# Key chunks 2 and 3 ahead of values 0 and 1, and the experts' outputs in feature halves

## The chip, the cores and the metric

The kernel runs on all 8 cores of one Trainium2 chip, one batch element per core, with no exchange between them. The metric is the device time of the slowest core in microseconds (us). Engines are called by their names or by the profile's short ones: TensorE (PE; PEld are its weight loads), VectorE (DVE), ScalarE (ACT), GpSimd (POOL) and SyncE (SP), whose queue issues most transfers.

## The reference, cut to what matters

Two layers, each a gated cross-attention and a gated feed-forward part, on x of 56 tokens by 256 features per core:

```python
x = x + tanh(g_xattn[0]) * L0_xattn(layernorm(x), ctx)      # 16 query heads, 4 key/value heads of 128, 1500 context tokens
x = x + tanh(g_ffn[0])   * L0_ffn(layernorm(x))             # ternary weights, Hadamard transform
x = x + tanh(g_xattn[1]) * L1_xattn(layernorm(x), ctx)      # 16 heads of 16, clipped scores, own layer norm
x = x + tanh(g_ffn[1])   * L1_ffn(layernorm(x))             # mixture of experts
# in L0_xattn
k = rmsnorm((ctx @ Wk + bk).reshape(1500, 4, 128)); v = ctx @ Wv + bv
# in L1_ffn: 32 routed experts (the best 6 of a token count) and 2 shared ones, 176 hidden features each
out = sum_e gate[:, e] * (relu(x @ w1[e] + b1[e]) @ w2[e] + b2[e])
```

## The kernel before, in words

All five engines run programs written out by hand; semaphores alone set who waits for whom, and every engine takes its own list in order. So an instruction that waits holds up whatever stands behind it in its list.

**Context projections (start).** The 1500 context tokens are 12 chunks of 125. A product of full precision is made of three single-pass ones: context and weights are split into a high part (a cast, `chi`, `whi`) and the rest (`clo`, `wlo`, VectorE), and TensorE adds hi*hi, hi*lo and lo*hi. Context arrives in pieces of two chunks, piece 0 in two halves on ScalarE's queue, the rest on SP's. Weights for keys (`w_raw` 0 and 1) and values (2 and 3) are four loads on SP's queue. `two chunks at once` (L768) makes keys 0 and 1 into PSUM banks 0 and 1 and then values 0 and 1 into banks 2 and 3. After that a loop over c = 2..11 makes keys c (`project(0, c)`, L704), turns normalised keys c - 3 into columns (`keys_to_columns`, L716) and makes the values of `VALUES_AT[c]`. Each key chunk goes PSUM -> VectorE adds the bias (`bias_keys`, L1160) -> ScalarE squares (L545) -> VectorE sums (L1177) -> GpSimd takes the root and scales (L459, L462) -> TensorE transposes -> ScalarE casts (`keys_high`, L517) and VectorE takes the rest (`keys_low`). Key tokens lie in 3 slots, so the bias of chunk c (c of 3 or more) waits for the transposes of chunk c - 3. Values go from PSUM to SBUF by ScalarE (`values_out`, L536), and `project(1, c)` waits until the values two chunks before it are copied (`v_copied`).

**Attention of layer 1.** Per chunk: scores (`scores1`, L988), exponential on ScalarE (L659), clipping on VectorE (L1420), product with values (`values1_product`, L1002). Scores run two chunks ahead of products; three score banks rotate. The last chunk is done in two halves. Then VectorE scales the result (`o1`, L1426) and TensorE multiplies it with the output weights (`delta`, L1012), 128 columns per half of the features, the halves on partitions 0 to 63 and 64 to 127.

**Experts (end).** `hidden(b)` (L1057) makes six blocks of hidden features of 17 experts on each partition half; VectorE adds the bias, clips and gates. `hidden_to_columns(n)` (L1068) transposes four tiles, ScalarE copies them (L674), `outputs(n)` (L1082) multiplies with the second weights. One partition half holds one half of the experts, each with all 256 features; `residual` (L1287) adds both to x in two dependent steps, and one transfer stores x.

`keep_clock` issues products on constants that nobody reads, where TensorE would otherwise have none: `WARM` of them first, three around the first key chunks, `KEEP` after `delta`. A product with 32-bit operands on both sides shows as two records in the profile.

```python
WARM, SLOTS = 10, 3
VALUES_AT = {3: (2,), 4: (3,), 5: (4,), 6: (5,), 8: (6,), 9: (7,), 10: (8,)}
```

Of the kernel before, what the change touches and what calls it, by code (L numbers as in the profile page):

```python
# [41 lines left out]
VALUES_AT = {3: (2,), 4: (3,), 5: (4,), 6: (5,), 8: (6,), 9: (7,), 10: (8,)}  # L42
# [31 lines left out]
WARM = 10  # L74
# [4 lines left out]
H_BANKS = (0, 1, 2, 6)  # L79
# [39 lines left out]
def flamingo_program(nc, a, out):  # L119
    with ExitStack() as ctx:  # L120
# [49 lines left out]
        for b in range(NB):  # L170
# [91 lines left out]
        rs, rs2 = (sb(n, [P, 1]) for n in ("rs", "rs_squared"))  # L262
        st2, mv2 = sb("split_stats", [P, 12]), sb("split_mv", [P, 2])
# [29 lines left out]
         xt_copied, w_hi, w_lo, wl_split, c_hi, c_lo, bk_spread, bk_ready, k_done, v_done, k_biased, v_copied, k_squared, k_summed, kr_ready, k_scaled,  # L293
         kt_done, kt_hi, kt_lo) = (sem(n) for n in (
            "dve_chain", "pool_chain", "act_chain", "mhalf_set", "ones_set", "oT_set", "var_ready", "rstd_ready",
            "xn_ready", "xT_done", "xT_copied", "w_hi", "w_lo", "w1kv_lo_ready", "ctx_hi", "ctx_lo", "bk_spread", "bk_ready", "k_done", "v_done", "k_biased",
# [43 lines left out]
        def _(sp):  # L340
# [94 lines left out]
            sp.wait_ge(x_ready, 2)  # L435
            sp.dma_start(out, x[:S, :]).then_inc(stored, 16)
            sp.wait_ge(stored, 16)
# [50 lines left out]
        def _(act):  # L488
# [13 lines left out]
            act.dma_start(bk_row[:1, :], a["L0_bk"]).then_inc(bk_in, 16)  # L502
# [35 lines left out]
            for c in range(NC):  # L538
# [14 lines left out]
                for v in (0, 1) if c == 1 else VALUES_AT.get(c, ()):  # L553
                    values_out(v)
# [116 lines left out]
            for n, (i0, i1) in enumerate(groups):  # L671
                act.wait_ge(ht_done, n + 1)
                whole = min(i1, NT - 1)
                ins = act.copy(hT[:, i0:whole, :], ps[3 + 2 * (n % 2)][:, 0:(whole - i0) * P].rearrange("p (i s) -> p i s", s=P))  # L674
                if i1 == NT:
                    ins = act.copy(hT[:TAIL, NT - 1, :], ps[3 + 2 * (n % 2)][:TAIL, (whole - i0) * P:(whole - i0 + 1) * P])
                ins.then_inc(ht_copied, 1)

        @block.tensor
        def _(pe):  # L680
# [15 lines left out]
            def project(kv, c):  # L696
# [3 lines left out]
                if c >= 2:  # L700
                    pe.wait_ge((k_biased, v_copied)[kv], c - 1)
# [7 lines left out]
            def keys_to_columns(c):  # L709
                pe.wait_ge(k_scaled, c + 1)  # L710
                if c == 0:
                    pe.wait_ge(id_in, 16)
# [373 lines left out]
            for b in range(2):  # L1086
                hidden(b)
# [500 lines left out]
```

## Time and profile before

| | |
|---|---|
| time, median of 3 runs | 185.99 us (185.97 to 186.02) |
| the profiled execution | 186.2 us |
| its spans by core | 183.2 to 184.2 us, core 4 the longest |
| around the span (186.2 - 184.2) | 2.0 us |
| mean granted clock by core | 1.000, cores 4 and 5 0.997 |
| busy: PE, DVE, ACT, POOL | 96%, 66%, 51%, 22% |

Busy shares are of the span. PE's records overlap, so its share says that it seldom has nothing to do, not that each record is at its fastest. The span runs from the first to the last instruction of a core; times of rows count from its start. Rows are of core 4, the longest, where no other core is named. In the windows view PEclk is the granted TensorE clock as a share of its upper level (1.00 is 2.4 GHz, 0.50 is 1.2 GHz).

### The profile page before, as it was taken

The numbers are of one execution on the slowest core, as the hardware profiler recorded it, in microseconds if no ns is written. First come the engines' busy times: TensorE is split into PE (matmuls) and PEld (weight loads), VectorE is DVE, ScalarE is ACT, GpSimd is POOL, SyncE is SP. The second block draws the span as 40 slices with busy tenths as digits, with TensorE's granted clock in tenths as the row PEclk, the third lists the DMA queues.
The fourth block names the chain that finished last, engine by engine and source line by source line (L and its number), as shares of the span: only waits on it lengthen the run. The fifth ranks groups of instructions, "written<-read, shape, count | busy, mean of one in ns | idle before, by whom it ended". The sixth has DMA issues, their size and how long they took to land.

```text
span 184.1 us, 3664 instructions; the slowest of 8 cores (183.2 to 184.2 us)
## 1 busy us (share of the span) xinstructions
PE 176.2 (96%) x1464; PEld 132.2 (72%) x1464; DVE 121.6 (66%) x336; ACT 93.1 (51%) x144; POOL 40.0 (22%) x45
## 2 busy tenths in 40 slices
PE   7999999999999999999999999999999898999993
PEld 7588785586877898988979778888788653235661
DVE  0487887699989988848924295965685567874102
ACT  2583666198857677864743246434988401012120
POOL 0007988568820440000500020010000001000000
PEclk9999999999999999999999999999999999999999
DMA  5999999400000794999639998078344495000000
GB/s 145 212 286 328 308 351 232 123 2 5 0 0 0 166 232 111 284 207 304 233 64 207 286 251 293 24 151 182 97 142 117 120 266 153 0 4 0 0 0 12
DMA packets 16715, 27.15 MB, mean 147 GB/s; under 512 B 849, under 2 KB 11979, under 8 KB 16316
## 3 DMA queue, kind: packets, MB, share of 16 engines
q1 hardware_dynamic: 16266, 26.62, 53.0%
q10 hardware_dynamic: 434, 0.32, 1.0%
q8 instruction: 11, 0.18, 0.5%
q14 instruction: 4, 0.03, 0.1%
HBM read 26.88 MB, written 0.06 MB: 146 GB/s over the span
## 4 chain that ended last, share of the span: by engine, by line
PE 70%; DVE 14%; ACT 8%; issue 4%; DMA 2%; POOL 0%; DVEq 0%; ACTq 0%
PE psum L807 10%; PE psum L704 10%; PE psum L1082 6%; PE psum L820 5%; PE psum L754 4%; PE psum L988 4%; PE psum L1057 4%; PE psum L884 3%; PE psum L768 3%; PE psum L898 3%; PE psum L1002 3%; DMA w_raw<-in_w_kv 2%; PE psum L837 2%; PE psum L727 2%; PE psum L716 2%
## 5 line engine op out<-in xcount | busy, mean ns | idle before, releaser
L807 PE MATMUL psum<-probsT,v 125*128 125x224 f32 x96 | 22.7, 363 | 0.1
L459 POOL TENSOR_TENSOR k_r<-k_var,minus_half 125x4 f32<-125x4 f32 x12 | 14.1, 1173 | 19.5 <-DVE k_var L1179 19.4
L807 PEld LDWEIGHTS psum<-probsT,v 125*128 125x128 f32 x96 | 16.3, 190 | 1.7 <-issue 0.9
L754 PE MATMUL psum<-kT_hi_lo,qT_hi 128*112 128x500 f32 x48 | 17.0, 405 | 0.2 <-DVE s_max L1223 0.2
L583 ACT COPY probsT<-psum 125x448 f32<-125x448 f32 x17 | 9.0, 531 | 15.6 <-PE psum L820 15.5
L704 PE MATMUL psum<-w_hi,ctx_hi 128*125 128x512 f32 x40 | 16.7, 417 | 0.0
L1223 DVE CUSTOM_DVE_ANT_0 probs<-psum,mask 112x500 f32<-112x500 f32 x24 | 15.8, 674 | 1.4 <-issue 1.4
L704 PE MATMUL psum<-w_lo,ctx_hi 128*125 128x512 f32 x40 | 15.8, 395 | 0.0
L704 PE MATMUL psum<-w_hi,ctx_lo 128*125 128x512 f32 x40 | 15.8, 394 | 0.0
L659 ACT ACTIVATE p<-psum,m_exp_bias,m_exp_scale 125x896 f32<-125x896 f32 (+1 forms) x13 | 13.2, 1042 | 2.9 <-PE psum L988 2.9
L820 PEld LDWEIGHTS psum<-ident,probs 112*125 112x125 f32 x96 | 13.9, 189 | 0.5
L820 PE MATMUL psum<-ident,probs 112*125 112x112 f32 x96 | 14.1, 271 | 0.1
L545 ACT ACTIVATE k_sq<-k_tok 125x512 f32<-125x512 f32 x12 | 7.6, 633 | 12.7 <-DVE k_tok L1160 12.7
L476 POOL TENSOR_SCALAR f_w_raw<-f_w_raw,w_scale 128x2048 f32<-128x2048 f32 x3 | 6.7, 2233 | 32.7 <-DVE w_scale L1153 32.7
L577 ACT ACTIVATE probs<-probs,s_neg_max 112x1500 f32<-112x1500 f32 x8 | 12.3, 1545 | 2.5 <-DVE s_neg_max L1228 2.5
L462 POOL TENSOR_TENSOR k_tok<-k_tok,k_r 125x512 f32<-125x512 f32 x12 | 12.9, 1073 | 0.9
L674 ACT COPY e_hT<-psum 128x512 f32<-128x512 f32 (+1 forms) x6 | 3.4, 568 | 15.5 <-PE psum L1068 15.5
L1420 DVE TENSOR_SCALAR p<-p 125x896 f32<-125x896 f32 (+1 forms) x13 | 7.7, 590 | 5.3 <-ACT p L659 5.3
L1233 DVE TENSOR_SCALAR probs<-probs,row_recip 112x1500 f32<-112x1500 f32 x8 | 11.0, 1371 | 0.3
L1057 PE MATMUL psum<-e_w,xnT 128*64 128x512 f32 (+1 forms) x48 | 11.1, 590 | 0.0
L1082 PE MATMUL psum<-e_w,e_hT 128*64 128x256 f32 x92 | 11.0, 385 | 0.0
L1160 DVE TENSOR_TENSOR k_tok<-psum,bk 125x512 f32<-125x512 f32 x12 | 8.2, 687 | 3.6 <-PE psum L716 1.7
(238 smaller groups left out, 388.1 us busy)
## 6 DMA issues: line engine op xcount, KB each, us to landing
e_w<-in_e_w SPq DMA_DIRECT2D x10, 512.0 KB, 5.1
e_w<-in_e_w SPq DMA_DIRECT2D x6, 768.0 KB, 12.2
wq<-in_L_Wq SPq DMA_DIRECT2D x1, 2048.0 KB, 15.3
wo<-in_L_Wo SPq DMA_DIRECT2D x4, 512.0 KB, 7.8
e_b<-in_e_b SPq DMA_DIRECT2D x2, 748.0 KB, 8.1
e_w<-in_e_w SPq DMA_DIRECT2D x2, 640.0 KB, 13.0
ctx_raw<-in_ctxT SPq DMA_DIRECT2D x5, 250.0 KB, 9.2
w_raw<-in_w_kv SPq DMA_DIRECT2D x4, 256.0 KB, 6.5
```

Source lines behind the costliest of these rows:

```text
L459: pool.tensor_tensor(r, kvar[:, c % SLOTS, :], mhalf[:CH, 0:NKV], ALU.pow).then_inc(kr_ready, 1)
L462: pool.tensor_tensor(k, k, r.unsqueeze(2).broadcast_to([CH, NKV, HD]), ALU.mult).then_inc(k_scaled, 1)
L577: act.activation(probs[:TT, u % 4, :], probs[:TT, u % 4, :], ACT.Exp, bias=nmx[:, u:u + 1], accum_out=rsum[:, u:u + 1]).then_inc(exp_done, 1)
L659: act.activation(p[:CH, c % PSETS, r0:r1], psum[:CH, b + r0:b + r1, 0:KC * QR], ACT.Exp, bias=e_bias[:, c:c + 1], scale=e_scale[:, c:c + 1 ...
L704: mm = pe.matmul(ps[2 * kv + c % 2][:CH, :], t[:, c // PC, kc, c % PC * CH:(c % PC + 1) * CH], w[:, kc, kv * NKV * HD:(kv + 1) * NKV * HD] ...
L754: mm = pe.matmul(ps[m % 3][:TT, 0:SB], qq[:, 2 * u:2 * u + 2, :].rearrange("p h s -> p (h s)"), kT[:, u // 2, part, n * SB:(n + 1) * SB], ...
L807: mm = pe.matmul(ps[6 + gk % 2][:, 0:QG], V[:CH, c, gk * HD:(gk + 1) * HD], pT[:, r % 2, cc, :], start=c == 0, stop=c == NC - 1)
L820: mm = pe.transpose(ps[4 + r % 2][:CH, cc * QG + j * TT:cc * QG + (j + 1) * TT], probs[:TT, (2 * gk + j) % 4, c * CH:(c + 1) * CH], ident[ ...
L1057: mm = pe.matmul(ps[H_BANKS[b % len(H_BANKS)]][k * TP:(k + 1) * TP, 0:cols.stop - cols.start], xnT[:, c, 0, :], w1[b][:, c, k, :], start=c ...
L1082: mm = pe.matmul(ps[4][k * TP:(k + 1) * TP, 0:H], hT[:w, i, k * TP:(k + 1) * TP], second, start=i == 0 and k == 1, stop=i == NT - 1)
L1223: dve.tensor_tensor_reduce(out=probs[:TT, u % 4, n * SB:(n + 1) * SB], in0=ps[m % 3][:TT, 0:SB], in1=mask[:TT, n * SB:(n + 1) * SB], scale ...
L1233: dve.tensor_scalar(probs[:TT, u % 4, :], probs[:TT, u % 4, :], rrec[:, u:u + 1], None, ALU.mult).then_inc(p_ready, 1)
```

## The change

- **Start.** The two halves of context piece 0 are cast by VectorE (not ScalarE); the order of the three products becomes hi*hi, lo*hi, hi*lo. The load of the key bias goes from ScalarE's queue to SP's, behind the first weights; context piece 1 goes ahead of the value weights on SP's queue, and its cast ahead of theirs on ScalarE. Eight filler products in place of ten, and none around the first keys.
- **Order.** Keys 2 and 3 (banks 5 and 6) come ahead of values 0 and 1. ScalarE copies values 0, 1 and 2 in its step c = 3 (0 and 1 were in step 1).
- **Attention of layer 1.** The scores of chunk 11 come right behind those of chunk 10; `o1` is scaled in two halves.
- **Experts.** Output products have one half of the features in each partition half, 128 columns in place of 256, twice as many; transposes come in pairs of groups over three banks; one more hidden block comes ahead of the gates' transpose. The residual is kept in the same halves (`x_halves`): one step at the end, two transfers (SP's and ScalarE's queue).

```diff
-VALUES_AT = {3: (2,), 4: (3,), 5: (4,), 6: (5,), 8: (6,), 9: (7,), 10: (8,)}
+VALUES_AT = {3: (0, 1, 2), 4: (3,), 5: (4,), 6: (5,), 8: (6,), 9: (7,), 10: (8,)}
-WARM = 10
+WARM = 8
+K_BANKS = {2: 5, 3: 6}
-H_BANKS = (0, 1, 2, 6)
+H_BANKS, HT_BANKS = (0, 1, 2, 6), (3, 5, 7)
...
             load_kv(0)
+            sp.dma_start(bk_row[:1, :], a["L0_bk"]).then_inc(bk_in, 16)
             load_kv(1)
+            load_ctx(1)
             load_kv(2)
             load_kv(3)
-            load_ctx(1)
...
             weights_high(0)
-            for c in range(KC):
-                act.wait_ge(ctx0_in[c], 16)
-                act.copy(chi[:, 0, c], ctx_raw[:, 0, c]).then_inc(c_hi, 1)
             weights_high(1)
-            weights_high(2)
             act.wait_ge(bk_spread, 1)
             act.copy(bk[:CH, :], ps[4][:CH, :]).then_inc(bk_ready, 1)
+            ctx_high(1)
+            weights_high(2)
             weights_high(3)
-            ctx_high(1)
...
-                for v in (0, 1) if c == 1 else VALUES_AT.get(c, ()):
+                for v in VALUES_AT.get(c, ()):
                     values_out(v)
...
-            for kv in range(2):
+            def two_chunks(kv):
...
-                    for m, (t, w) in enumerate(THREE(chi, clo, whi, wlo)):
-                        pe.wait_ge((w_hi, w_lo, w_hi)[m], KC * kv + kc + 1)
+                    for m, (t, w) in enumerate(((chi, whi), (clo, whi), (chi, wlo))):
+                        pe.wait_ge((w_hi, w_hi, w_lo)[m], KC * kv + kc + 1)
...
-                        keep_clock(1, 7, ones[:, :])
...
-                    elif kv == 0:
-                        keep_clock(2, 7, ones[:, :])
+
+            two_chunks(0)
             for c in range(2, NC):
                 project(0, c)
+                if c == SLOTS:
+                    two_chunks(1)
                 if c >= SLOTS:
                     keys_to_columns(c - SLOTS)
-                for v in VALUES_AT.get(c, ()):
+                for v in VALUES_AT.get(c, ())[-1:]:
                     project(1, v)
...
-                if c + 2 < NC:
+                if c < NC - 3:
                     scores1(c + 2)
+                if c == NC - 4:
+                    scores1(NC - 1)
                 values1_product(c)
...
-                    for k in range(2):
-                        second = w2[:, i, k, :] if i < NT - 1 else w2t[:TAIL, k, :]
-                        mm = pe.matmul(ps[4][k * TP:(k + 1) * TP, 0:H], hT[:w, i, k * TP:(k + 1) * TP], second,
-                                       start=i == 0 and k == 1, stop=i == NT - 1)
+                    for e in range(2):
+                        second = w2[:, i, e, :] if i < NT - 1 else w2t[:TAIL, e, :]
+                        for k in range(2):
+                            mm = pe.matmul(ps[4][k * TP:(k + 1) * TP, 0:P], hT[:w, i, e * TP:(e + 1) * TP],
+                                           second[:, k * P:(k + 1) * P], start=False, stop=i == NT - 1 and e == 1)
...
             for c in range(KC):
-                dve.wait_ge(c_hi, c + 1)
+                dve.wait_ge(ctx0_in[c], 16)
+                dve.tensor_copy(chi[:, 0, c], ctx_raw[:, 0, c]).then_inc(c0_hi, 1)
+                dve.wait_ge(c0_hi, c + 1)
                 dve.tensor_tensor(clo[:, 0, c], ctx_raw[:, 0, c], chi[:, 0, c].bitcast(F32), ALU.subtract).then_inc(c_lo, 1)
-            weights_low(1)
+                weights_low(c)
...
-            for k in range(2):
-                ins = dve.tensor_scalar(x[:, k * P:(k + 1) * P], d[k * TP:(k + 1) * TP, :], rstd3[k * TP:(k + 1) * TP, 0:1], None,
-                                        ALU.mult)
-            ch.link(ins)
-            ch.link(dve.tensor_tensor(x[:, :], x[:, :], x_beta[:, :], ALU.add))
+            dve.scalar_tensor_tensor(out=x_halves[:, :], in0=d[:, :], scalar=rstd3[:, 0:1], in1=x_halves[:, :],
+                                     op0=ALU.mult, op1=ALU.add)
...
             dve.wait_ge(y_done, 1)
-            residual(4, lambda k: gate[k * TP:(k + 1) * TP, 3:4], x_ready)
+            dve.scalar_tensor_tensor(out=x_halves[:, :], in0=ps[4][:, 0:P], scalar=gate[:, 3:4], in1=x_halves[:, :],
+                                     op0=ALU.mult, op1=ALU.add).then_inc(x_ready, 1)
```

Two places where the order of instructions moves. The first is ScalarE's list from the square of key chunk 0 (`k_sq`) on; `k_tok` are key tokens, `kT_hi_lo` keys as columns, `v` values. Before:

```order
13 L545 ACTIVATE k_sq<-k_tok 125x512 [waits k_biased] x2
14 L491 CAST ctx_hi<-ctx_raw 128x500 [waits in_ctx2]
15 L536 COPY v<-psum 125x512 [waits v_done] x2
16 L545 ACTIVATE k_sq<-k_tok 125x512 [waits k_summed,k_biased] x2
17 L491 CAST ctx_hi<-ctx_raw 128x500 [waits in_ctx3]
18 L517 CAST kT_hi_lo<-psum 128x4x125 [waits kT_done]
19 L536 COPY v<-psum 125x512 [waits v_done]
```

And now:

```order
10 L544 ACTIVATE k_sq<-k_tok 125x512 [waits k_biased] x2
11 L494 CAST ctx_hi<-ctx_raw 128x500 [waits in_ctx2]
12 L544 ACTIVATE k_sq<-k_tok 125x512 [waits k_summed,k_biased] x2
13 L494 CAST ctx_hi<-ctx_raw 128x500 [waits in_ctx3]
14 L516 CAST kT_hi_lo<-psum 128x4x125 [waits kT_done]
15 L535 COPY v<-psum 125x512 [waits v_done] x3
```

The copies of values 0 and 1 have moved behind the squares of key chunks 2 and 3, the cast of context piece 3 and the cast of key columns 0.

The second is TensorE's list in the experts, from the first hidden blocks (`e_w,xnT`) to the last output (`e_w,e_hT`); `ident,gates` is the gates' transpose, `ident,e_h` those of the hidden features. Before:

```order
459 L1057 MATMUL psum<-e_w_69,xnT 64x512 x8
460 L1090 MATMUL psum<-ident,gates 34x64
461 L1057 MATMUL psum<-e_w_69,xnT 64x512 x4
462 L1093 MATMUL psum<-e_b_99,gatesT 64x256
463 L1057 MATMUL psum<-e_w_69,xnT 64x512 x4
464 L1068 MATMUL psum<-ident,e_h 128x128 x4
465 L1057 MATMUL psum<-e_w_69,xnT 64x512 x4
466 L1068 MATMUL psum<-ident,e_h 128x128 x4
467 L1082 MATMUL psum<-e_w_52,e_hT 64x256 x8
```

And now, to the end of the stage:

```order
456 L1068 MATMUL psum<-e_w_69,xnT 64x512 x12
457 L1101 MATMUL psum<-ident,gates 34x64
458 L1068 MATMUL psum<-e_w_69,xnT 64x512 x4
459 L1105 MATMUL psum<-e_b_99,gatesT 64x128 x2
460 L1068 MATMUL psum<-e_w_69,xnT 64x512 x4
461 L1079 MATMUL psum<-ident,e_h 128x128 x8
462 L1068 MATMUL psum<-e_w_69,xnT 64x432 x4
463 L1094 MATMUL psum<-e_w_52,e_hT 64x128 x16
464 L1079 MATMUL psum<-ident,e_h 128x128 x8
465 L1094 MATMUL psum<-e_w_52,e_hT 64x128 x32
```

Transposes now come eight at a time, three times in all, where four came six times, and output products have 128 columns, twice as many.

## Rows read from the trace of the kernel before

**Rows 1.** Chain of waits, start: us at start, us, what (a transfer on ScalarE's queue).

```profile
1.17 6.32 DMA ctx_raw<-in_ctxT
```

**Rows 2.** PE in order of time, 10 to 17 us: start, us, instruction, count.

```profile
10.23 0.61 PE L686 MATMUL psum<-ones 128*128 128x128 f32 x4
10.59 0.71 PE L768 MATMUL psum<-w_hi,ctx_hi 128*125 128x512 f32 x2
...
13.46 0.39 PE L704 MATMUL psum<-w_hi,ctx_hi 128*125 128x512 f32 x1
...
16.24 0.59 PE L716 MATMUL psum<-ident,k_tok 125*128 125x125 f32 x4
16.59 0.47 PE L704 MATMUL psum<-w_hi,ctx_hi 128*125 128x512 f32 x1
```

**Rows 3.** ACT in order of time, first loads: core 4, then cores 1 and 2.

```profile
10.35 0.61 ACT L491 CAST ctx_hi<-ctx_raw 128x500 fp32r<-128x500 f32 x1 [0.36 <-DMA ctx_raw<-in_ctxT]
...
8.49 0.62 ACT L497 CAST w_hi<-w_raw 128x512 fp32r<-128x512 f32 x1 [1.03 <-DMA w_raw<-in_w_kv]
...
9.01 0.62 ACT L497 CAST w_hi<-w_raw 128x512 fp32r<-128x512 f32 x1 [0.82 <-DMA w_raw<-in_w_kv]
```

**Rows 4.** POOL in order of time: the scaling of key chunk 0.

```profile
14.73 1.04 POOL L462 TENSOR_TENSOR k_tok<-k_tok,k_r 125x512 f32<-125x512 f32 x1
```

**Rows 5.** PE and ACT in order of time: from transposes to a square; then three ACT steps.

```profile
35.30 0.59 PE L716 MATMUL psum<-ident,k_tok 125*128 125x125 f32 x4
...
36.73 0.63 ACT L545 ACTIVATE k_sq<-k_tok 125x512 f32<-125x512 f32 x1 [4.00 <-DVE k_tok L1160]
...
19.10 0.59 ACT L491 CAST ctx_hi<-ctx_raw 128x500 fp32r<-128x500 f32 x1
19.59 0.57 ACT L517 CAST kT_hi_lo<-psum 128x500 fp32r<-128x500 f32 x1
20.06 0.59 ACT L536 COPY v<-psum 125x512 f32<-125x512 f32 x1
```

**Rows 6.** PE in order of time, the first filler products.

```profile
1.05 4.58 PE L686 MATMUL psum<-ones 128*128 128x128 f32 x20 [1.05 <-DVE ones L1137]
```

**Rows 7.** Windows at the end, cores 0 and 4: us, busy by engine, PEclk, DMA, GB/s.

```profile
183.00:184.00 1.00, 0.00 (x0) 0.00 (x0) 0.00 (x0) 0.00 (x0) 0.00 (x0) 1.00 0.15 49
...
183.00:184.00 1.00, 0.00 (x0) 0.00 (x0) 0.00 (x0) 0.00 (x0) 0.00 (x0) 0.50 0.17 57
```

**Rows 8.** PE in order of time, the last output products: core 0, then core 4.

```profile
180.33 0.65 PE L1082 MATMUL psum<-e_w_tail,e_hT 48*64 48x256 f32 x4
...
180.40 0.65 PE L1082 MATMUL psum<-e_w_tail,e_hT 48*64 48x256 f32 x4
```

**Rows 9.** ACT and DVE in order of time: last exponential, scaling of its result.

```profile
143.62 1.34 ACT L659 ACTIVATE p<-psum,m_exp_bias,m_exp_scale 125x448 f32<-125x448 f32 x2 [0.27 <-PE psum L988]
...
147.04 0.39 DVE L1426 SCALAR_TENSOR_TENSOR o1T<-psum,o_sums 128x224 f32<-128x224 f32 x1
```

**Rows 10.** PE in order of time: the gates' transpose, which waits.

```profile
158.41 0.23 PE L1090 MATMUL psum<-ident,gates 64*34 64x64 f32 x1 [0.35 <-DVE gates L1502]
```

**Rows 11.** Chain of waits, experts: second biases, four transposes.

```profile
160.51 0.57 PE psum L1093 x2
...
162.95 0.59 PE psum L1068 x4
```

**Rows 12.** PE in order of time: eight transposes of one size and what follows them.

```profile
46.12 1.09 PE L737 MATMUL psum<-ident,q 128*128 128x128 f32 x8 [0.44 <-DVE q L1203]
46.97 0.50 PE L704 MATMUL psum<-w_hi,ctx_hi 128*125 128x512 f32 x1
```

**Rows 13.** Groups by line and form: records, busy us, mean ns, idle before.

```profile
L1082 PE MATMUL psum<-e_w,e_hT 128*64 128x256 f32 x92 | 11.0, 385 | 0.0
...
L1012 PE MATMUL psum<-wo,o1T 128*64 128x128 f32 x16 | 1.1, 277 | 0.5 <-DVE o1T L1426 0.5
```

**Rows 14.** DVE in order of time: the residual's two steps at the end.

```profile
181.10 1.07 DVE L1287 SCALAR_TENSOR_TENSOR x<-psum,gate,x 64x256 f32<-64x256 f32 x2 [10.27 <-PE psum L1082]
```

More of the change, by code:

```diff
@@ L434, in _ @@
                 load_w1(EARLY + i // 2, i % 2)
[L435 to L437 removed]
+            sp.wait_ge(x_ready, 1)
+            sp.dma_start(out[:, 0:P], x_halves[:S, :]).then_inc(stored, 16)
+            sp.wait_ge(stored, 32)
         @block.gpsimd
@@ L699, in project @@
                     pe.wait_ge(c_lo, PIECES.index(c) + 2)
-                if c >= 2:
+                if c >= 2 and not (kv == 0 and c in K_BANKS):
                     pe.wait_ge((k_biased, v_copied)[kv], c - 1)
+                bank = 2 + c % 2 if kv else K_BANKS.get(c, c % 2)
                 for kc in range(KC):
                     for m, (t, w) in enumerate(THREE(chi, clo, whi, wlo)):
-                        mm = pe.matmul(ps[2 * kv + c % 2][:CH, :], t[:, c // PC, kc, c % PC * CH:(c % PC + 1) * CH],
+                        mm = pe.matmul(ps[bank][:CH, :], t[:, c // PC, kc, c % PC * CH:(c % PC + 1) * CH],
                                        w[:, kc, kv * NKV * HD:(kv + 1) * NKV * HD],
@@ L1031, in _ @@
             pe.wait_ge(w2_in[0], 32)
-            pe.wait_ge(oc_ready, 1)
             pe.wait_ge(oc_set, 1)
-            delta([o1[:, j, :] for j in range(H1 // HR)], lambda c, cols: wo1[:, c, cols], False, True).then_inc(wo1_done, 1)
+            for j in range(H1 // HR):
+                pe.wait_ge(oc_ready, 1 + j // 2)
+                mm = delta([o1[:, j, :]], lambda c, cols: wo1[:, j, cols], False, j == H1 // HR - 1)
+            mm.then_inc(wo1_done, 1)
             keep_clock(KEEP, 0, second)
@@ L1090, in _ @@
             pe.transpose(ps[7][:NE, 0:TP], g[:TP, :], ident[:TP, :TP]).then_inc(gt_done, 1)
-            hidden(2)
+            hidden(3)
             pe.wait_ge(gt_copied, 1)
-            pe.matmul(ps[4][:TP, 0:H], gT[:, :], b2[:NE, :], start=True, stop=False)
-            hidden(3)
+            for k in range(2):
+                pe.matmul(ps[4][k * TP:(k + 1) * TP, 0:P], gT[:, :], b2[:NE, k * P:(k + 1) * P], start=True, stop=False)
+            hidden(4)
             hidden_to_columns(0)
-            hidden(4)
             hidden_to_columns(1)
+            hidden(5)
             outputs(0)
-            hidden(5)
-            for n in range(2, len(groups)):
-                hidden_to_columns(n)
-                outputs(n - 1)
-            outputs(len(groups) - 1).then_inc(y_done, 1)
+            hidden_to_columns(2)
+            hidden_to_columns(3)
+            outputs(1)
+            outputs(2)
+            hidden_to_columns(4)
+            hidden_to_columns(5)
+            for n in range(3, len(groups)):
+                mm = outputs(n)
+            mm.then_inc(y_done, 1)
         @block.vector
@@ L1281, in _, with residual @@
             outputs_out(NKV - 1)
-            def residual(bank, scalar_of, sem_=None):
+            def residual(bank, scalar_of):
                 for k in range(2):
```

49 lines of the change are left out of this document (26 added, 23 removed).

## The prediction

> **What bounds the kernel now.** I read the cores first, then the chain of waits, then TensorE in order of time. From about 8.5 us to the last attention chunk TensorE hardly ever waits: what delays it there delays the end by as much, unless a later wait takes it up, and I find none long enough. So the start is read as "when does TensorE reach a given product", the end as "what lies on the chain after the last exponential". At the start a transfer ends last: the second half of context piece 0 takes 6.32 us to 7.49 [rows 1]. At the end it is TensorE's list in the experts, then two dependent steps of VectorE [rows 14].
>
> The sum is made against the profiled execution: span 184.2 on core 4, and 2.0 around it. The median of the runs is 0.2 below that execution, which I take off last.
>
> **Start, what is gained.** Before, values 0 and 1 run from 10.59 to 13.46 (2.87), keys 2 and 3 from there to 16.24 (2.78), then the transposes of chunk 0, and at 16.59 the products of values 2 [rows 2]. Now keys 2 and 3 come first, so they need context piece 1 early. It landed just before 10.35 on core 4, as the fifth load on SP's queue [rows 3]; now only two weight loads and a small one are ahead of it, about the bytes that landed by 8.49 on core 1 and 9.01 on core 2, where ScalarE waited for the third load [rows 3]. I take 8.7, with 8.3 and 10.35 as ends. The cast takes 0.61 [rows 3], VectorE's subtraction of the same size about as much, with hops 1.3: keys 2 start at 10.0. Casts of piece 0 move to VectorE (the same cast, 250 wide, between 0.2 and the 0.61 of the 500 wide one); keys 0 and 1 then end near 9.5 and do not decide. Add 2.78 and 2.87: the transposes of chunk 0 start at 15.65, 0.6 sooner than 16.24. Their input was scaled by 15.77 before [rows 4]; VectorE's list up to it is no longer than it was, and two casts leave ScalarE's, so I take it as ready. The filler removed is 0.36 [rows 2] in a stretch that now waits for loads anyway; it is counted at nothing here, and its other effect is a rival below.
>
> **Start, the wait that is added.** The products of values 2 write the bank of values 0 and wait until ScalarE has copied that. This copy now stands behind the square of key chunk 3. The square needs the bias of chunk 3, whose slot is that of chunk 0, so the bias waits for the transposes of chunk 0, which TensorE does just before. All that follows them is therefore a wait of TensorE. From the start of such transposes to the square behind the bias is 1.43 (35.30 to 36.73) [rows 5]. Square to next step: 0.63 less the overlap of 0.1 that neighbouring steps show. Cast of context piece 3: 0.49; cast of key columns 0: 0.47; copy: 0.59 [rows 5]. In all 1.43 + 0.53 + 0.49 + 0.47 + 0.59 = 3.5. Values 2 then start at 15.65 + 3.5 = 19.15 in place of 16.59: **+2.55** on TensorE. The ends, by the landing: with 8.3 keys 2 start at 9.6 and it is +2.15; with 10.35 they start at 11.65 and it is +4.2. Behind values 2 stand keys 4 and all else of TensorE; VectorE, ScalarE and GpSimd get ahead in the stop but live on what TensorE makes, so it is not won back; I allow 0.1 for shorter waits behind it: **+2.45**.
>
> **The clock.** The stop leaves TensorE without products for about 3 us, and no filler covers it. At the end of the trace core 4 makes its last product at 181.05 and core 0 at 180.98 [rows 8]; between 183 and 184 the granted clock of core 4 is 0.50 (1.2 GHz), that of core 0 still 1.00 [rows 7]. So a stop of this length takes the upper level away on some cores and not on others. The metric is the slowest of eight, so I take it as lost on at least one. Its price: the first 20 filler records take 4.58, or 0.23 each, at the lower level, later ones 0.09 (four in 0.36) [rows 2, 6]. A low stretch like that first one, spent in TensorE's work, loses half of it, 2.3; part of it falls into the stop itself. Between 0 and 2.3 I take **+1.7**.
>
> **Attention and delta.** Scores of chunk 11 come 0.5 sooner, but its exponential uses the buffer of chunk 8 and waits for that product, which now stands behind these scores; ScalarE waited 0.27 there [rows 9], so the gain is at most that: **-0.2**. Scaling in halves lets TensorE begin after about half of 0.39 [rows 9], and the second half hides behind its products: **-0.1**. The smaller norm steps on VectorE bring the gates 0.3 sooner and give nothing: TensorE now has three hidden blocks ahead of the gates' transpose, longer than the gates took. The copies into the halved residual lie where VectorE waits for exponentials.
>
> **Experts.** (1) The wait of 0.35 for the gates goes [rows 10]; (2) second biases take 0.57 [rows 11] as two records of 256 columns in one partition half; with 128 columns in both halves at once they take between a quarter of that and all of it, and I take 0.35, so -0.2; (3) four transposes take 0.59 with the changes of form around them [rows 11], eight of that size 0.85 to the next product (46.12 to 46.97) [rows 12], so each of three mergers gives 2 x 0.59 - 0.85 = 0.33, together 1.0. Sum **-1.55** (between -1.1 and -1.9). ScalarE's copies and VectorE's gating stay ahead of it: TensorE has an output or hidden group between each pair of transposes and the products that need its copy. (4) Twice as many output products of half the width: the same form stands in the multiplication with the output weights, 16 records in 1.1, the last 0.277 of it: 0.055 each [rows 13]. 192 of them are 10.6. The 92 wide ones are busy for 11.0, drains of about 0.28 in each of five groups among it [rows 13]; 96 of them are 10.0 without and 11.5 with these. So the edit is worth between +0.6 and -0.9, and I count it at nothing.
>
> A rule of the Trainium skill speaks against this edit: TensorE: Matmul & The Clock Gate, section Back-to-back issue gap, gives about 81 ns for each product of 128 columns in a stream of weight loads and products. By it the 192 records would take 14.9 (an estimate from that page), 4.3 more than by the row, and the forecast would be about 192. The row has the same form in this kernel, so it decides.
>
> **End.** Two steps of 256 columns take 1.07 together [rows 14]; one of 128 columns, between half of one step and a whole one, about 0.35: **-0.7**. Two transfers side by side in place of one: nothing either way.
>
> **Sum.** 184.2 + 2.45 + 1.7 - 0.3 - 1.55 - 0.7 = 185.8; with 2.0 around it 187.8, less 0.2: **187.6**.
>
> **Rivals.**
> - *The clock holds.* The stop comes, but the slowest core keeps its level, as core 0 did at the end [rows 7]. 187.6 - 1.7 = 185.9. Against it: eight cores, and one is enough.
> - *No stop, and faster.* One mechanism: the copy of values 0. If it ends before TensorE finishes the transposes of chunk 0, the start gains the 0.6 and the end its 2.55: 186.0 - 0.6 - 2.55 = 182.8. The point that decides is whether the bias of chunk 3 can go ahead of those transposes; the order of waits says it can't.
> - *Piece 1 lands no sooner*, at 10.35, as the sharing with ScalarE's loads may keep it: +4.2 in place of +2.55, 189.3.
> - *The clock is lost at the start too.* Without the filler TensorE waits for the second half of piece 0 and again for piece 1; a core that loses its level there pays another 1.7: 189.3.
> - *Weight loads pace the narrow products.* If 64 loads in a row keep the whole 1.1/16 = 0.069 per record [rows 13], 192 records cost 13.2, 2.6 more: 190.2. The page named above points the same way.
>
> **How the numbers follow.** Forecast (stop, and clock lost on the slowest core) 0.57, by itself 186.9 to 188.6; clock holds 0.15; no stop 0.07; piece 1 late 0.08; clock lost twice 0.09; paced by loads 0.04. A measurement of this kernel can tell about 0.2% from no change, that is 185.6 to 186.4. Faster: all of "no stop" and a third of "clock holds", 0.12. Same: the rest of that, and a little of the forecast's low end, 0.11. Slower: 0.77. The range 185.6 to 189.5 leaves out "no stop", a third of "clock holds", the loads and some of the two cases at 189.3.
>
> **What would show it.** In order of time TensorE waits about 3 us before the first values 2, released by ScalarE's copy of values; ScalarE's square ahead of that is released by VectorE's bias, this by TensorE's transposes. The granted clock of some cores falls to half shortly after, and their spans are the longest. Keys 2 start near 10. In the experts transposes come as three groups of eight with less than 0.9 to the next product, narrow output records stand 0.055 apart, and after the last of them one VectorE step of about 0.35 follows. I am wrong if values 2 follow the transposes at once, if no core's clock falls, or if the narrow products take more than 11.

## The result, and the profile of the changed kernel

| | before | after |
|---|---|---|
| median of six executions | 186.00 us (185.91 to 186.47) | 190.67 us (189.21 to 192.34) |
| after / before | | 1.0225, 95% interval 1.0179 to 1.0271 |

The change costs some 4.2 us by the ratio and 4.7 by the medians, where 1.6 was forecast; the forecast range ended at 189.5. Ratios leave out executions that lie more than 1.5% above the fastest of their kernel: those in which a whole die kept a lower clock (199.7 to 211 us, two of the kernel before among them), but also some in which only single cores were late, namely the profiled one here (192.34), two of four of run 1, three of ten of run 2 and two of the kernel before.

Cores come first again. Three of them are three different cases:

```profile
core 0: 184.7 us, clock 1.000
...
core 2: 187.4 us, clock 0.982
...
core 5: 190.5 us, clock 0.991
```

Core 0 never lost its clock. Core 2 was at half of it for about 6.7 us, (1 - 0.982) x 187.4 / 0.5. Core 5 is 3.1 longer than core 2 at a higher mean clock, so something else must be added there. Of 48 core spans in the six executions, 8 lie at 184.3 to 184.9 with a clock of 1.000, 36 at 185.7 to 188.2 with 0.991 or 0.982, and 4 at 189.3 to 190.5. The slowest of eight counts, so these four set the time of the three executions in which they are.

TensorE in order of time, from the transposes of chunk 0 to those of chunk 1 (start, us, instruction, count, idle time before it), core 0 and then core 2:

```profile
15.54 0.59 PE L721 MATMUL psum<-ident,k_tok 125*128 125x125 f32 x4
19.53 0.47 PE L707 MATMUL psum<-w_hi,ctx_hi 128*125 128x512 f32 x1 [3.40 <-DVE ctx_lo L1144]
...
22.41 0.59 PE L721 MATMUL psum<-ident,k_tok 125*128 125x125 f32 x4
...
15.50 0.59 PE L721 MATMUL psum<-ident,k_tok 125*128 125x125 f32 x4
19.48 0.76 PE L707 MATMUL psum<-w_hi,ctx_hi 128*125 128x512 f32 x1 [3.40 <-DVE ctx_lo L1144]
...
24.74 1.03 PE L721 MATMUL psum<-ident,k_tok 125*128 125x125 f32 x4
```

The stop is there on both: values 2 follow the transposes by 3.99 and 3.98, where they followed by 0.35 [rows 2]. Behind it the twelve products of values 2 take 2.88 on core 0 (22.41 less 19.53) and 5.26 on core 2. The granted clock in windows says why (us, busy by engine, PEclk, DMA, GB/s; the first line is core 0, the others core 2):

```profile
20.00:22.00 2.00, 2.00 (x10) 1.57 (x10) 0.14 (x1) 0.59 (x1) 1.92 (x3) 1.00 0.97 313
...
18.00:20.00 2.00, 0.52 (x1) 0.49 (x2) 1.90 (x6) 1.83 (x4) 1.92 (x2) 0.71 0.93 295
20.00:22.00 2.00, 2.00 (x6) 1.56 (x5) 0.10 (x1) 0.00 (x0) 1.92 (x3) 0.50 1.01 344
22.00:24.00 2.00, 2.00 (x6) 1.51 (x6) 0.00 (x0) 0.59 (x1) 0.87 (x2) 0.50 0.98 342
```

On core 2 TensorE's clock fell to 0.50, that is 1.2 GHz, while it had no products, and stayed there through the twelve products of values 2. Seven of the eight cores show such a stretch between 18 and 28 us; core 0 does not.

The releaser that the view names for the stop, VectorE's low part of context (L1144), is the instruction that happened to end last before. ScalarE's list on core 0 shows the chain that was forecast. VectorE's shows where it was longer:

```profile
17.30 0.63 ACT L544 ACTIVATE k_sq<-k_tok 125x512 f32<-125x512 f32 x1 [3.00 <-DVE k_tok L1177]
17.83 0.59 ACT L494 CAST ctx_hi<-ctx_raw 128x500 fp32r<-128x500 f32 x1
18.33 0.57 ACT L516 CAST kT_hi_lo<-psum 128x500 fp32r<-128x500 f32 x1
18.80 1.07 ACT L535 COPY v<-psum 125x512 f32<-125x512 f32 x2
```

```profile
15.20 0.67 DVE L1144 TENSOR_TENSOR ctx_lo<-ctx_raw,ctx_hi 128x500 fp32r<-128x500 f32 x1
15.79 0.67 DVE L1194 TENSOR_REDUCE k_ss<-k_sq 125x4 f32<-125x512 f32 x1
16.49 0.17 DVE L1196 TENSOR_SCALAR k_var<-k_ss 125x4 f32<-125x4 f32 x1
16.57 0.69 DVE L1177 TENSOR_TENSOR k_tok<-psum,bk 125x512 f32<-125x512 f32 x1
```

Square, cast of piece 3, cast of key columns, copies of values: 17.30 to 18.80 is 1.50, as summed from [rows 5]. But the bias of chunk 3 (16.57) stood behind VectorE's own list, which has no gap from 15.20 to it; the transposes had ended 0.44 earlier (15.54 + 0.59). From transposes to square it is 1.76, not 1.43. Seven cores show the bias 0.43 to 0.45 behind the end of the transposes. Only on core 5 did the transposes release it, and there the square starts 1.43 after them (20.42 to 21.85):

```profile
21.12 0.69 DVE L1177 TENSOR_TENSOR k_tok<-psum,bk 125x512 f32<-125x512 f32 x1 [1.01 <-PE psum L721]
```

The start of core 5, beside that of core 0 (TensorE in order of time; core 5 first):

```profile
1.05 3.78 PE L688 MATMUL psum<-ones 128*128 128x128 f32 x16 [1.05 <-DVE ones L1153]
5.74 1.21 PE L774 MATMUL psum<-w_hi,ctx_hi 128*125 128x512 f32 x2 [0.91 <-ACT w_hi L500]
6.75 1.05 PE L774 MATMUL psum<-w_hi,ctx_lo 128*125 128x512 f32 x2
...
16.72 0.40 PE L707 MATMUL psum<-w_hi,ctx_lo 128*125 128x512 f32 x1
...
20.42 0.59 PE L721 MATMUL psum<-ident,k_tok 125*128 125x125 f32 x4
...
1.05 3.46 PE L688 MATMUL psum<-ones 128*128 128x128 f32 x16 [1.05 <-DVE ones L1153]
4.72 0.73 PE L774 MATMUL psum<-w_hi,ctx_hi 128*125 128x512 f32 x2 [0.21 <-ACT w_hi L500]
5.29 0.63 PE L774 MATMUL psum<-w_hi,ctx_lo 128*125 128x512 f32 x2
```

ScalarE's first cast of weights waits for its load:

```profile
5.07 0.62 ACT L500 CAST w_hi<-w_raw 128x512 fp32r<-128x512 f32 x1 [1.65 <-DMA w_raw<-in_w_kv]
...
4.05 0.62 ACT L500 CAST w_hi<-w_raw 128x512 fp32r<-128x512 f32 x1 [0.63 <-DMA w_raw<-in_w_kv]
```

Here the first weights came 1.0 later than on core 0 and the filler had ended: TensorE stood for 0.91. Then pairs of products are 0.86 to 1.01 apart in place of 0.46 to 0.57, and this pace lasts until 16.7. The transposes of chunk 0 start at 20.42, 4.9 later than on core 0. The stop of core 5 comes on top of it.

The late load alone does not do it. Core 1 had its first weights at 5.12 and paused for longer, yet its first pairs run at the upper pace (0.57 to the next) and its transposes start at 16.05; its 16 filler records had taken 3.39, not 3.78:

```profile
5.79 0.73 PE L774 MATMUL psum<-w_hi,ctx_hi 128*125 128x512 f32 x2 [1.35 <-ACT w_hi L500]
```

The later edits, on core 0, whose clock held: TensorE in order of time, then VectorE's last step.

```profile
150.22 1.09 PE L1019 MATMUL psum<-wo,o1T 128*64 128x128 f32 x16 [0.23 <-DVE o1T L1442]
...
162.37 0.23 PE L1101 MATMUL psum<-ident,gates 64*34 64x64 f32 x1
...
166.63 1.09 PE L1079 MATMUL psum<-ident,e_h 128*128 128x128 f32 x8
167.65 1.67 PE L1068 MATMUL psum<-e_w,xnT 128*64 128x432 f32 x8
169.15 1.92 PE L1094 MATMUL psum<-e_w,e_hT 128*64 128x128 f32 x32
171.00 1.09 PE L1079 MATMUL psum<-ident,e_h 128*128 128x128 f32 x8
...
181.65 0.65 PE L1094 MATMUL psum<-e_w_tail,e_hT 48*64 48x128 f32 x8
```

```profile
182.35 0.35 DVE L1525 SCALAR_TENSOR_TENSOR x_halves<-psum,gate,x_halves 128x128 f32<-128x128 f32 x1 [11.52 <-PE psum L1094]
```

No wait for the gates any more; eight transposes take 1.02 to the next product (0.85 was taken); 32 narrow outputs take 1.85, 0.058 each; one last step of 0.35. So the later edits do what they are meant to.

### The profile page after: what moved, and what is told of

Its sections match the earlier page's. It is cut to its first block, busy times and chain, and to the rows that moved or that the text cites. A ratio compares the mean times of both kernels' runs of the same rounds, so it can differ in the third digit from the quotient of the medians.

```text
span 190.5 us, 3839 instructions; the slowest of 8 cores (184.7 to 190.5 us)
## 1 busy us (share of the span) xinstructions
PE 179.8 (94%) x1552; PEld 139.1 (73%) x1552; DVE 121.9 (64%) x338; ACT 92.3 (48%) x142; POOL 40.1 (21%) x45
## 4 chain that ended last, share of the span: by engine, by line
PE 73%; DVE 12%; ACT 8%; issue 3%; DMA 2%; POOL 0%; DVEq 0%; ACTq 0%
PE psum L707 11%; PE psum L814 10%; PE psum L1094 6%; PE psum L1068 6%; PE psum L827 5%; PE psum L774 4%; PE psum L759 4%; PE psum L995 4%; PE psum L891 3%; PE psum L905 3%; PE psum L1009 2%; DMA w_raw<-in_w_kv 2%; PE psum L844 2%; PE psum L732 2%; PE psum L721 2%
## 5 line engine op out<-in xcount | busy, mean ns | idle before, releaser
L707 PE MATMUL psum<-w_hi,ctx_hi 128*125 128x512 f32 x40 | 18.0, 451 | 3.1 <-DVE ctx_lo L1144 3.1
L707 PE MATMUL psum<-w_lo,ctx_hi 128*125 128x512 f32 x40 | 16.9, 424 | 0.0
L707 PE MATMUL psum<-w_hi,ctx_lo 128*125 128x512 f32 x40 | 16.7, 417 | 0.0
L707 PEld LDWEIGHTS psum<-w_hi,ctx_hi 128*125 128x125 f32 x40 | 8.2, 206 | 5.8 <-DVE ctx_lo L1144 4.1
L1094 PEld LDWEIGHTS psum<-e_w,e_hT 128*64 128x64 f32 x184 | 10.1, 137 | 0.8 <-issue 0.8
```

What stands on the lines that cost most here:

```text
L707: mm = pe.matmul(ps[bank][:CH, :], t[:, c // PC, kc, c % PC * CH:(c % PC + 1) * CH], w[:, kc, kv * NKV * HD:(kv + 1) * NKV * HD], start=kc ...
L1094: mm = pe.matmul(ps[4][k * TP:(k + 1) * TP, 0:P], hT[:w, i, e * TP:(e + 1) * TP], second[:, k * P:(k + 1) * P], start=False, stop=i == NT ...
```

## The experiments

All kernels are the changed one with an edit, or the kernel before with a part of the change ("later edits" are those from the attention of layer 1 on). Ratios are to runs of the kernel before on the same chip.

**1. ScalarE's copies of values 0 and 1 ahead of the square.**

```diff
+                for v in VALUES_AT.get(c, ())[:-1]:
+                    values_out(v)
                 act.wait_ge(k_biased, c + 1)
...
-                for v in VALUES_AT.get(c, ()):
+                for v in VALUES_AT.get(c, ())[-1:]:
                     values_out(v)
```

> Only change: ScalarE copies values 0 and 1 ahead of the square of key chunk 3 instead of behind it. Theory A (TensorE stops 3.4 us because that copy stands behind the square, and the clock drop that follows costs another 2.0 to 2.6 on most cores): values 2 start within 0.6 of the transposes of chunk 0, at about 16.0 on core 0 in place of 19.53, no core shows a lower granted clock between 18 and 28 us, spans of 181.3 on cores whose first products start by 5.3; the time is 183.3 if no core is late at the start, up to 187 if one is. Theory B (the copy is only the last of several waits; the bias of chunk 3 or the low part of context piece 2 would stop values 2 or keys 4 next): a stop of 1 us or more stays between 16 and 22 us and the spans are 183.5 or more.

183.81, 183.98, 186.70 and 187.71 us. No core shows a low stretch. Core 0, TensorE:

```profile
15.62 0.59 PE L723 MATMUL psum<-ident,k_tok 125*128 125x125 f32 x4
16.32 0.47 PE L709 MATMUL psum<-w_hi,ctx_hi 128*125 128x512 f32 x1
```

and VectorE:

```profile
18.84 0.67 DVE L1146 TENSOR_TENSOR ctx_lo<-ctx_raw,ctx_hi 128x500 fp32r<-128x500 f32 x1
```

Values 2 follow by 0.70, and the low part of context, which the view had named as releaser, now comes 2.5 after them: it never held them. 28 of 32 core spans are 181.2 to 182.2; the four others, 184.4 to 185.8 with a clock of 0.999 to 1.000, make the two long executions. Theory A holds, B falls.

**2. Filler in the stop.**

```diff
                     keys_to_columns(c - SLOTS)
+                if c == SLOTS:
+                    keep_clock(16, 7, ones[:, :])
```

> Only change: 16 filler products of 128 columns (32 records, 2.9 us at 0.09 each) between the transposes of chunk 0 and values 2. Theory A: the stop stays as long (values 2 at 19.5 on core 0), but no core's granted clock falls behind it; every core whose first products start by 5.3 has the 184.7 that core 0 had with the clock at 1.000; the time is 186.7 where no core is late at the start, up to 190.5 where one is. Theory B (the lower clock is not caused by TensorE's pause but comes with the stage, or from the start): cores still show 0.98 to 0.99 and 186 to 187.4.

Ten executions have a median of 189.11; the ratio, 1.0095 (1.0051 to 1.0138), is that of seven. Four lie at 187.09 to 187.42. Core 5 of the profiled one:

```profile
15.84 0.59 PE L721 MATMUL psum<-ident,k_tok 125*128 125x125 f32 x4
16.27 3.74 PE L688 MATMUL psum<-ones 128*128 128x128 f32 x32
19.82 0.46 PE L707 MATMUL psum<-w_hi,ctx_hi 128*125 128x512 f32 x1
```

Values 2 start as late as before, but at full pace, and every core has a granted clock of 0.998 or more. 72 of 80 spans are 184.5 to 185.6: core 0's case is now everybody's. The drop comes from the pause, not from the stage. The eight others are at 186.6 to 189.4. The one of them in the trace (core 0, 187.8) is a late start again, with transposes of chunk 0 at 18.79; the other seven have no trace.

**3. Filler of the kernel before at the start; the stop stays.**

```diff
-WARM = 8
+WARM = 10
...
                     if kv == 0 and kc == 0:
+                        keep_clock(1, 7, ones[:, :])
...
+                    elif kv == 0:
+                        keep_clock(2, 7, ones[:, :])
```

> Only change: the filler of the kernel before is back (ten products first, three around the first keys); the stop is untouched. Theory A (the late core, 190.5 in the profiled run, is a late first weight load after a filler that ends too soon, so the first keys run at half pace): no core's first transposes start after 16.6, core spans are 184.9 to 187.6, the slowest by the stop and its clock drop alone; time 189.3. Theory C (the late core is late by its loads alone, whatever TensorE did): one core in some runs still has 189 or more, and time stays at 190.5.

189.26, 189.54 and 189.86; ratio 1.0176 (1.0152 to 1.0201). All transposes of chunk 0 start at 16.05 to 16.75 and the spans of these three executions end at 188.0. Late starts are gone, the drop is not; runs 4 to 7, which keep this filler too, have no late core either. Even this filler is no full cover: three of 64 executions of the kernel before have one core at 186.9 to 189.6, and no trace shows how these started. A holds; 189.3 was expected, 189.5 is their median.

**4. Copies first (1) and filler at the start (3) together.**

> Copies of values 0 and 1 ahead of the square and the filler of before at the start. Theory A: both losses gone, every core at 181.4 to 182.2 with a clock of 0.997 or more, time 183.9. Theory B: 185.5 or more by the next wait. Theory C: one core 4 us longer than the others, time 186 to 188.

184.43 us, ratio 0.9896 (0.987 to 0.9921); all 32 spans 181.4 to 183.0. A holds, 0.5 longer than expected: first products wait behind the filler, and the transposes of chunk 0 start at 15.9 to 16.8.

**5. The later edits alone, on the start of the kernel before.**

> The kernel before with the change's edits from the attention of layer 1 on (scores, scaling in halves, experts, residual) and nothing of its start. Theory A (core 0 of the changed kernel, whose clock held, gains 0.25 in attention and delta, 1.4 in the experts and 0.7 at the end): every span 2.35 shorter than before, 181.1 to 182.1, and the time 2.35 under that of before on the same chip, 183.9 to 184.2, 0.3 to 0.6 less than the run with copies first and filler (184.43). Theory D (the start edits gain the forecast 0.6 once the stop is gone): this run is slower than that one, 185.0.

183.9 us, ratio 0.986 (0.9845 to 0.9875), all spans 180.9 to 182.4: 2.6 faster than before, and the fastest version here without late cores. The mended start of run 4 is 0.5 slower than the old one, so D falls.

**6. Transposes in six groups of four again, outputs still narrow.**

```diff
-            hidden(4)
             hidden_to_columns(0)
+            hidden(4)
             hidden_to_columns(1)
-            hidden(5)
             outputs(0)
-            hidden_to_columns(2)
-            hidden_to_columns(3)
-            outputs(1)
...
+            hidden(5)
+            for n in range(2, len(groups)):
+                hidden_to_columns(n)
+                outputs(n - 1)
```

> As the run of the later edits alone, but the transposes of hidden features in six groups of four, each ahead of the outputs of the group before, as in the kernel before; outputs still 128 wide. Theory A (each of three mergers saves 0.33): 1.0 slower than the run of the later edits alone. Theory E (the gain in the experts is that of the narrow outputs and the gates' wait, the mergers give nothing since the copies were waited for by nobody): within 0.3 of it.

184.68 us, ratio 0.9906 (0.9888 to 0.9924): 0.8 slower than run 5. The mergers are worth 0.8, not 1.0; E falls. On core 0 of both, 0.44 of it is in the transposes (3.51 against 3.07 to the next products) and 0.26 in the outputs, which come in five groups in place of three.

**7. The other half: the mended start alone** (runs 1 and 3 on the change's start, the end as before).

> The other half: the change's start with copies of values 0 and 1 ahead of the square and the filler of before, and nothing of the edits from the attention of layer 1 on. Theory A (the start edits save nothing even without the stop, since first products wait behind the filler and keys 2 for the low part of piece 1): values 2 start 0.2 to 0.8 later than before on most cores, time 0.2 to 0.6 slower than before. Theory D: 0.6 faster than before.

186.53 us, ratio 1.0005 (0.9996 to 1.0015). Values 2 start at 16.44 to 17.33, before at 15.82 to 16.65, so later as expected; of that at most 0.3 reaches the time, less than expected. Part of the difference is the trace of before, whose slowest core (184.2) is faster than usual: in the 18 executions of the kernel before in this ratio the slowest core takes 184.55 in the mean, in the ten of this run 184.72, the same as in its own trace (184.7). D's gain of 0.6 is ruled out.

**8. Run 1 with five filler products.**

```diff
-WARM = 8
+WARM = 5
```

> As the run with copies first (eight filler products), with five filler products, which end near 3.3 us, so that every core has nothing to do for 1.2 us or more until the first weights (4.6 to 5.8). Theory A (a late core loses because TensorE pauses between filler and first keys): all or nearly all cores run the first keys at the lower pace (records of a pair 0.86 apart rather than 0.46), transposes of chunk 0 start at 19 to 20.5, spans 184.8 to 186, and the granted clock shows nothing of it; time 187 to 188. Theory C (a late core is late by its loads): spans as with eight, 181.4 to 182.2.

187.58 us, ratio 1.006 (1.0046 to 1.0073). Core 2:

```profile
1.06 2.50 PE L690 MATMUL psum<-ones 128*128 128x128 f32 x10 [1.06 <-DVE ones L1155]
5.08 1.22 PE L776 MATMUL psum<-w_hi,ctx_hi 128*125 128x512 f32 x2 [1.52 <-ACT w_hi L500]
...
14.75 0.39 PE L709 MATMUL psum<-w_hi,ctx_lo 128*125 128x512 f32 x1
...
19.12 0.59 PE L723 MATMUL psum<-ident,k_tok 125*128 125x125 f32 x4
```

Its first weights are not late (5.08), and it still runs at the lower pace until 14.75. 49 of 64 spans are now 183.8 to 186.2. So it is the pace and not the load that makes a core late, as A says; but transposes start at 16.9 to 19.1, since other cores reach the upper pace sooner, where I expected 19 to 20.5 on nearly all. This run shortens the filler and lengthens the pause at once, so by itself it does not tell the two apart.

**9. The later edits with wide outputs** (x whole, residual in two steps, biases 256 wide).

```diff
-                    for e in range(2):
-                        second = w2[:, i, e, :] if i < NT - 1 else w2t[:TAIL, e, :]
-                        for k in range(2):
-                            mm = pe.matmul(ps[4][k * TP:(k + 1) * TP, 0:P], hT[:w, i, e * TP:(e + 1) * TP],
-                                           second[:, k * P:(k + 1) * P], start=False, stop=i == NT - 1 and e == 1)
+                    for k in range(2):
+                        second = w2[:, i, k, :] if i < NT - 1 else w2t[:TAIL, k, :]
+                        mm = pe.matmul(ps[4][k * TP:(k + 1) * TP, 0:H], hT[:w, i, k * TP:(k + 1) * TP], second,
+                                       start=i == 0 and k == 1, stop=i == NT - 1)
```

> The later edits alone, but with output products 256 wide as before, x kept whole, the residual in two dependent steps and one transfer; the merged transposes, gates' order, scores and scaling stay. Theory A (narrow outputs and narrow second biases are worth 0.2 to 0.4 in TensorE's list and the residual 0.7): 0.9 to 1.1 slower than the run of the later edits alone. Theory F (weight loads pace the narrow products, a loss of some 2.6 that other gains hide): 1.9 faster than it.

184.78 us, ratio 0.9927 (0.991 to 0.9944): 0.9 slower than run 5 by the times, 1.2 by the ratios. Core 0, TensorE:

```profile
165.89 1.90 PE L1087 MATMUL psum<-e_w,e_hT 128*64 128x256 f32 x16
167.71 1.09 PE L1073 MATMUL psum<-ident,e_h 128*128 128x128 f32 x8
```

16 wide records take 1.82, 32 narrow ones 1.85 (169.15 to 171.00 above). By these the narrow products cost 0.2 over 192; from the first output to the tail products, transposes left out, it is 0.12 (10.44 in run 5, 10.32 here). The gain is the shorter last step and the narrow biases (0.37 in place of 0.57). F falls.

**10. Run 5 with one line of the change's start: copies of values 0 and 1 in step 3.**

```diff
-                for v in (0, 1) if c == 1 else VALUES_AT.get(c, ()):
+                for v in (0, 1, 2) if c == 3 else VALUES_AT.get(c, ()):
                     values_out(v)
```

> The later edits alone with the start of the kernel before, and one thing of the change's start: ScalarE copies values 0 and 1 in its step 3, behind the square of key chunk 3, not in step 1. Keys 2 and 3 still come behind values 0 and 1, the filler is as before. Theory A (the place of this copy alone makes the stop and the clock drop): values 2 start 3 to 3.6 us behind the transposes of chunk 0, most cores show one or two low stretches behind it, spans 186.5 to 187.8, time 189.2 to 189.9. Theory G (it needs keys 2 and 3 ahead of values as well): the stop is under 1 us and the time under 185.

189.83, 190.09 and 190.38 us, ratio 1.0211 (1.0194 to 1.0228), 6.5 by the ratios over run 5. Core 2:

```profile
15.94 0.59 PE L720 MATMUL psum<-ident,k_tok 125*128 125x125 f32 x4
20.49 0.76 PE L708 MATMUL psum<-w_hi,ctx_hi 128*125 128x512 f32 x1 [3.96 <-DVE ctx_lo L1141]
```

The stop is even longer, 4.55 (I expected 3 to 3.6), and all eight cores drop. VectorE came to the bias of chunk 3 only 1.0 after the transposes had ended (15.94 + 0.59), and the square starts 2.32 after their start (18.26):

```profile
17.53 0.69 DVE L1173 TENSOR_TENSOR k_tok<-psum,bk 125x512 f32<-125x512 f32 x1
```

The trace of the kernel before has the same 2.32, from the transposes of chunk 0 (16.24 [rows 2]) to this square on ScalarE, where no product waited for it:

```profile
18.56 0.64 ACT L545 ACTIVATE k_sq<-k_tok 125x512 f32<-125x512 f32 x1 [2.14 <-DVE k_tok L1160]
```

Keys ahead of values are not needed for the stop: the place of two copies in ScalarE's list is enough. G falls.

**11. Filler at both places, the stop untouched** (2 and 3).

> The changed kernel with filler at both places: that of the kernel before at the start and 16 products in the stop. The stop itself is untouched. Theory A (three losses that add: the stop 3.4, the clock drop behind it about 2, a late start on single cores about 1 in the time): only the stop is left, all cores 184.7 to 186.0 with no low stretch before the end, time 187.4 to 187.9, that is 3.0 to 3.4 over the run with copies first and filler. Theory H (the filler in the stop only shifts the drop to a later place): cores at 0.99 and 189 or more.

187.66 us, ratio 1.0055 (1.0026 to 1.0083). Spans are 184.7 to 186.1 on all cores of nine executions; the tenth took 210.84. Only the stop is left: 3.2 over run 4 by the times, 3.0 by the ratios. A holds.

**12. Run 5 with the change's filler (eight products, none around the first keys).**

> The later edits alone with the start of the kernel before but the change's filler: eight products first and none around the first keys. Theory A (a pause ahead of the first keys costs a core 2 to 4 us on a core whose first weights are late, in either order of the start): some cores in some runs at 183.5 to 186, the others at 180.8 to 182; the time is 183.6 in runs where none is late and 185.5 to 188 where one is. Theory I (only the change's order of loads makes late cores): no core above 182.6, time 183.6.

186.44 us, ratio 1.0011 (0.9971 to 1.0051). In nine of ten executions (the other took 199.69) 15 of 72 spans, two of them in the trace, are 184.2 to 186.2 (one with a mean clock of 0.982, the others with 0.999 or 1.000), at least one in each; most others are 180.5 to 181.7. Late cores come with the old order of loads as well, so I falls; the part of A that some executions have none did not show. Less filler gains some 0.6 on a core that is not late (median span 181.1 against 181.75 in run 5) and costs 2.5 in the time. Core 5, one of the late ones:

```profile
1.05 3.78 PE L690 MATMUL psum<-ones 128*128 128x128 f32 x16 [1.05 <-DVE ones L1147]
5.56 1.19 PE L772 MATMUL psum<-w_hi,ctx_hi 128*125 128x512 f32 x2 [0.72 <-ACT ctx_hi L508]
```

## Why the prediction missed, step by step

The ratios, times 186.0, make a staircase from the kernel before to the changed one. Each ratio has an interval of 0.3 to 0.9 us on either side, so steps below 1 us are rough: the intervals of runs 4 and 5 overlap, and so do those of run 3 and the changed kernel.

| step | from runs | measured | forecast |
|---|---|---|---|
| later edits | 5 against before | -2.6 | -2.55 |
| start without a stop, filler kept | 4 against 5 | +0.7 | -0.6 |
| the stop | 11 against 4 | +3.0 | +3.05 |
| clock drop behind it | 3 against 11 | +2.2 | +1.7 |
| filler left out | after against 3 | +0.9 | 0 |
| sum | | +4.2 | +1.6 |

- **The steps that failed** are two terms of the start, 1.3 and 0.9 of the 2.6 between the two sums. The first is "the transposes of chunk 0 start at 15.65, 0.6 sooner than 16.24": it set one of the later cores of before [rows 2] against a typical start. Over seven cores without the late one it is 15.50 to 16.36 (keys 2 at 9.85 to 10.71), over the eight cores of before 15.41 to 16.30. The slowest gained nothing. With the filler kept it is a loss: in run 4 the slowest transposes start 0.34 later than in run 5 (16.80 for 16.46), and values 2 follow them by 0.70 in place of 0.35. That is the +0.7; run 7 against before gives +0.1, and neither is a gain of 0.6.
- The second is the filler removed: "it is counted at nothing here, and its other effect is a rival below." The rival got 0.09. I argued for the stop that one core of eight is enough to set the time, and did not apply it to the start, where the first weights can come after a filler that has ended at the lower pace. Run 12 prices it at 2.5 on the old start. Here less of it shows, as only three of six executions have a late core and the stop and the clock drop alone take the slowest core to 187.4 to 188.0 (run 3). Run 3 leaves 0.9 for it, net of what the filler costs; by the medians, with the execution of 192.34 in, it is 1.6. That it is there rests on the spans: 4 of 48 at 189.3 or more here, none of 24 in run 3.
- **The stop** has the place and the copies forecast, and a size of 3.99 on core 0 where 3.5 was forecast from transposes to values 2. The wait ahead of the bias of chunk 3 was wrong on seven of eight cores: VectorE's own list held it, not the transposes. The 1.43 was read on a later chunk [rows 5], while the 2.32 of chunk 3 stood in the same trace (run 10); here it is 1.76. So 0.33 was missing there, and some 0.15 in the copy and its hop. Run 1 keeps 0.70 of the 3.99 even with the copies first, so 3.3 is what the order costs. The forecast had 3.15 for this (19.15 - 15.65 - 0.35); that it comes so near is partly luck, as both the stop and the gap without it were taken too short.
- **The clock** fell, after the stop, on seven of eight cores, and the slowest were among them, as forecast; 1.7 was low by 0.5, as a core may stay low for all twelve products of values 2 (5.26 against 2.88).
- **Attention, delta** (core 0 of both traces): the first scores start 2.97 later than before, the products of `delta` on o1 2.60 later (150.22 for 147.62), so 0.37 is gained (0.3 forecast). The wait ahead of it fell from 0.51 to 0.23.
- **Experts** (core 0 of both traces): from the first hidden products to the tail products 24.59 in place of 25.99, so -1.40 (-1.55 forecast). The gates' wait (-0.35) and the biases (-0.22) came as forecast. The transposes gave -0.46, where 1.0 was forecast: eight take 1.02 to the next product, not 0.85. Hidden products in one group fewer gave -0.25 and the outputs, narrow but in fewer groups, -0.12, both counted at nothing. So this sum is near by terms that offset each other.
- **End**: from the last products to the end 2.4 for 3.1, -0.7 as forecast; the step took 0.35.
- **The narrow-product rival** is out: the records stand 58 ns apart here, with two column halves at work, near the 55 of [rows 13]. The Trainium skill (TensorE: Matmul & The Clock Gate, section Back-to-back issue gap) gives about 81 ns for products of this width between weight loads. The trace differs, so the measurement decides. By that figure of the Trainium skill 192 records would take 15.6 us (an estimate), 5.0 more than by the row; the 14.9 and 4.3 of the prediction are 184 records' worth.

What stays open: which core becomes late. The traces of the changed kernel and of runs 1, 2 and 12 have 32 starts with 16 filler records. In eleven these took 3.39 to 3.70, the last ones at the upper pace, and none was late, with pauses of up to 1.47. In 21 they took 3.76 to 3.79. Four of these were late, after pauses of 0.51 to 0.91; the others paused for 0.48 at most, except core 3 of run 12, which paused for 0.99 and was on time. So the lower pace and a pause together went with a late core, but what spared that one no run shows.

## What to carry to other kernels

When an instruction that frees a buffer is moved behind others on an in-order engine, follow those others back, engine by engine, to the engine that waits for the buffer. What is left of that chain when it gets there is its stop; moving two copies (run 10) cost 6.5 us of 184. Take each link from the row of the same chunk, as a list that is full can hold a step for longer than the wait that the program names. Filler that looks idle on most cores is insurance for the slowest one: price its removal over all cores and several executions, not on the core in the profile. A change with a good half and a bad half shows only its sum, so time the halves apart: here the later edits alone (183.9) beat both kernels.

## What the runs showed of the hardware that was not expected

At the start the pace can be half with the granted clock shown at 1.00. Core 5 of the changed kernel, window from 4 to 16 us:

```profile
4.00:16.00 12.00, 11.09 (x25) 7.05 (x25) 6.11 (x12) 4.89 (x9) 0.00 (x0) 1.00 0.99 282
```

25 records in 12 us, where core 0 has 46 and the same 1.00. So early on the pace has to be read from the spacing of records. Core 5 kept the lower pace through 11 us of products without a gap (5.74 to 16.7). After the stop the upper one came back 2.7 us into the products on core 5 (24.08 to 26.8) and 5.9 on core 2 (19.48 to 25.4).
